# Graph attention over 6144 nodes: the adjacency turned by transposing DMAs, masks two bytes apart, each AND in two halves

## The chip, the cores and the metric

The kernel runs on one core of one Trainium2 chip. The metric is the device time of an execution in microseconds. A core has TensorE (PE, with its weight loads apart as PEld), VectorE (DVE), ScalarE (ACT), GpSimd (POOL), SyncE (SP, which here issues nearly all DMAs) and 16 DMA engines.

## The reference

One layer of graph attention with 8 heads, then a residual and a LayerNorm:

```python
h = jnp.einsum('ni,hif->hnf', x, W)            # x (6144, 512), W (8, 512, 64)
s1 = jnp.einsum('hnf,hf->hn', h, a1)
s2 = jnp.einsum('hnf,hf->hn', h, a2)
scores = jax.nn.leaky_relu(s1[:, :, None] + s2[:, None, :], negative_slope=0.2)
scores = jnp.where(adj[None] > 0, scores, -9e15)
att = jax.nn.softmax(scores, axis=-1)
out = jnp.einsum('hnm,hmf->hnf', att, h)       # elu(out), heads side by side
x = _layernorm(x + elu(out))
```

adj is an int32 matrix of 6144 by 6144 zeros and ones, symmetric and with a full diagonal.

## The kernel before

The exponential of a leaky ReLU of s1[i] + s2[j] is a product of a factor of i and a factor of j, with one pair of factors where the sum is positive and another where it is not. So the attention is two masked sums over j for each i, of rows V that hold exp(s2) h and exp(s2) in two f16 parts (a high and a low one, REG = 130 columns). A mask says for each pair whether adj is set and which sign the sum has. Masks are bytes of fp8 and are TensorE's stationary operand: a matmul takes 128 j by 128 i of a mask and 130 columns of V.

The work is cut into NB = 6 blocks of 1024 nodes i (IBT = 8 tiles of 128), 8 heads in each, so 48 heads in all, and each head into NSEG = 6 segments of SEG = 8 tiles of 128 nodes j. One segment q goes so:

- ScalarE (six tiles) and VectorE (two tiles) compare s1 with s2 and write a mask cmp8 of 8 tiles by 1024 bytes (L536, L825), four buffers deep.
- take_positive on VectorE (L838) ANDs it, as int32 words, with the transposed adjacency adjt: the positive mask. take_negative (L846) XORs that with adjt: the negative mask, two buffers deep.
- TensorE runs 128 matmuls, 8 tiles j by 8 tiles i by two signs (L1184). Between segments 0 and 5 the order is all positive, then all negative.

At the end of a head low_parts on ScalarE (L620) and join on VectorE (L879) take the sums from PSUM, before TensorE may write these banks again. weigh, divide and elu follow (L890 to L907), and the rows go to HBM. Earlier blocks get their LayerNorm one tile at a time during later heads: VectorE takes statistics (L922 to L928), POOL works out the root in small steps (L1287 to L1303), ScalarE normalises (L645). The order in which these rows are taken in is a table, LN_AT, in segments.

The adjacency comes in units of 1024 nodes i by 256 nodes j, UNITS = 24 in a block. SP loads a unit as int32 (1 MB), VectorE casts it to bytes (L733), and TensorE turns it: 16 matmuls with the unit as weights and a small matrix mpack (L1094) pack four bytes of different j-rows into a 4-byte number in PSUM, which ScalarE copies out as int32 (L527 in the first block, L532 later). The factor by which the numbers are scaled (ROW_SCALE) is taken back in ac (L790). The first block goes straight into adjt. Units of later blocks are turned during the block before, three a head (UPH), stored to HBM (adjt_scratch), and in the last head of a block reload fetches them, a segment (four units) at a time.

Before the main loop stands a front of two phases. In the x phase TensorE transposes 48 tiles of x (L1105), multiplies for the scores (L1115) and turns these (L1125). In the h phase it computes h (L1157, 8 matmuls a tile as the records count them), and ScalarE and VectorE make V (L583 to L589, L801 to L814), which goes to HBM and back. Eight units are turned in the x phase, sixteen in the h phase (early_unit, late_unit). SP's queue is in order, and so are the others.

At L1184 a mask is read byte after byte; at L890 the two sums of a head are multiplied by ac.

Of the kernel before, what the change touches and what calls it, by code (L numbers as in the profile page):

```python
# [5 lines left out]
P = 128  # L6
F32, F16, BF16, F8 = mybir.dt.float32, mybir.dt.float16, mybir.dt.bfloat16, mybir.dt.float8e4
I32, I8, U8 = mybir.dt.int32, mybir.dt.int8, mybir.dt.uint8
# [3 lines left out]
ONE_F8 = 0x38  # L12
# [9 lines left out]
IBT = 8  # L22
SEG = 8
PER_BANK = 3


BYTE = (2.0 ** 6, 2.0 ** 14, 2.0 ** 22, 2.0 ** 29)
ROW_SCALE = (0.5, 8.0)

ACT_TILES = (0, 1, 2, 3, 4, 5)  # L30
DVE_TILES = (6, 7)
# [10 lines left out]
XR = 8  # L42


def bass_gat(nc, x, adj, W, a1, a2, out):
# [16 lines left out]
    adjt_d = nc.dram_tensor("adjt_scratch", [(NB - 1) * UNITS, P, 2 * IB], U8, kind="Internal").ap()  # L62
# [6 lines left out]
    with ctx:  # L69
# [29 lines left out]
        cmp_i8 = [c.bitcast(I8) for c in cmp8]  # L99
        cmp32 = [c.bitcast(I32) for c in cmp8]  # L100
        neg32 = [c.bitcast(I32) for c in neg8]
        posf = [c.bitcast(F8) for c in cmp8]
        negf = [c.bitcast(F8) for c in neg8]
# [13 lines left out]
        adj_f8 = sb("adj_f8", [P, IBT, 2 * P], U8)  # L117
# [29 lines left out]
        u_, t2_, t3_, s1r = (zf(1536 * k, NH * NT) for k in range(4))  # L147
# [4 lines left out]
        adj_st = [z[:, 4096 + 2048 * k:6144 + 2048 * k] for k in range(2)]  # L152
# [16 lines left out]
        mpack = sb("mpack", [P, P // 4], BF16)  # L169
        at_row = sb("at_row", [P, 32], F32)  # L170
        r32 = sb("r32", [P, P // 4], F32)
        rs = sb("rs", [P, 1], F32)
# [53 lines left out]
        ac_ready = sem("ac_ready")  # L226
# [10 lines left out]
        adj_turned = sem("adj_turned")  # L237
        adj_evac = sem("adj_evac")
# [52 lines left out]
        g_s2_turned = sem("g_s2_turned")  # L291
        g_s2_copied = sem("g_s2_copied")
        g_s2_stored = sem("g_s2_stored")
# [19 lines left out]
        x_r = x.rearrange("(t p) f -> t p f", p=P)  # L313
        out_r = out.rearrange("(t p) f -> t p f", p=P)
# [18 lines left out]

        EARLY = 8

        def early_unit(t):
            return (t - 14) // 4 if t >= 14 and t % 4 == 2 and (t - 14) // 4 < EARLY else None

# [9 lines left out]
        LAST_EVEN = EARLIER - 6  # L348
        LN_AT = [(i + NH + 1) * NSEG + 4 for i in range(LAST_EVEN + 1)]
        LN_AT += [LN_AT[LAST_EVEN] + 23 * k // 5 for k in range(1, 6)]  # L350
# [3 lines left out]
        LN_STORE = {q + (6 if i < LAST_EVEN else 5): i for i, q in enumerate(LN_AT)}  # L354
# [3 lines left out]
        def _(sp):  # L358
# [7 lines left out]
            def load_x(t):  # L366
                if t >= XR:
                    sp.wait_ge(x_turned, t - XR + 1)
                    sp.wait_ge(x_normed, t - XR + 1)
                sp.dma_start(xs[:, t % XR], x_r[t]).then_inc(x_loaded[t % XR], 16)  # L370

            for t in range(NT):
# [4 lines left out]
                if k is not None:  # L377
                    load_unit(k + 2)
            load_unit(EARLY + 1)
# [3 lines left out]
            sp.wait_ge(s1_stored, 16)  # L383
# [9 lines left out]
            for t in range(NT):  # L393
# [6 lines left out]
                if k is not None:  # L400
                    load_unit(k + 2)
                if t % (2 * SEG) == 2 * SEG - 1:
                    for e in range(2):
                        sp.wait_ge(v_stored[e], (t + 1) // 4 * 16)
                    load_v(0, t // (2 * SEG))

# [22 lines left out]
            def store_unit(m):  # L429
                sp.wait_ge(adj_evac, UNITS + m + 1)  # L430
                sp.dma_start(adjt_d[m], adj_st[m % 2]).then_inc(adj_stored[m % 2], 16)

            def reload(b, s):
                sp.wait_ge(neg_done, ((b - 1) * NH + NH - 1) * NSEG + s + 1)
                for e in range(2):
                    sp.wait_ge(adj_stored[e], ((b - 1) * UNITS + 4 * s + 4) // 2 * 16)
                m = (b - 1) * UNITS + 4 * s
                sp.dma_start(adjt[:, s * RB:(s + 1) * RB].rearrange("p (u i) -> p u i", u=4),
                             adjt_d[m:m + 4].rearrange("u p i -> p u i")).then_inc(adjt_loaded[s], 16)

            def load_s1(n):
                if n >= 2:
                    sp.wait_ge(cmp_act, (n - 1) * NSEG)
# [889 lines left out]
```

## Time and profile before

| | us |
|---|---|
| median of three runs | 2463.09 (2460.55 to 2465.24) |
| the profiled execution, its own time | 2461.44 |
| its span, first to last instruction | 2459.3 |
| busy: TensorE | 2410.1 |
| busy: weight loads | 2270.1 |
| busy: VectorE | 2275.7 |
| busy: ScalarE | 2180.9 |
| busy: POOL | 718.9 |

The span and the profile's times belong to one execution. Busy time of an engine is an average over the whole span; the front (to about 290 us) and the main loop have different limits. The mean granted clock of TensorE was 0.993 of its full 2.4 GHz.

### The profile page before, as it was taken

The numbers are of one execution on the slowest core, as the hardware profiler recorded it, in microseconds if no ns is written. First come the engines' busy times: TensorE is split into PE (matmuls) and PEld (weight loads), VectorE is DVE, ScalarE is ACT, GpSimd is POOL, SyncE is SP. The second block draws the span as 40 slices with busy tenths as digits, with TensorE's granted clock in tenths as the row PEclk, the third lists the DMA queues.
The fourth block names the chain that finished last, engine by engine and source line by source line (L and its number), as shares of the span: only waits on it lengthen the run. The fifth ranks groups of instructions, "written<-read, shape, count | busy, mean of one in ns | idle before, by whom it ended". The sixth has DMA issues, their size and how long they took to land.

```text
span 2459.3 us, 88294 instructions
## 1 busy us (share of the span) xinstructions
PE 2410.1 (98%) x39896; PEld 2270.1 (92%) x39896; DVE 2275.7 (93%) x2181; ACT 2180.9 (89%) x2649; POOL 718.9 (29%) x695
## 2 busy tenths in 40 slices
PE   7999999999999999999999999999999999999996
PEld 3444699999999999999999999999999999999996
DVE  5577899999999999999999999999999999999897
ACT  3398898989989999999999999999999999999895
POOL 0000000000022352443533534435335244253552
PEclk9999999999999999999999999999999999999998
DMA  8488855545756557765567665567655656423221
GB/s 259 155 254 270 289 182 173 192 157 203 264 170 216 196 186 251 252 207 198 169 217 258 223 216 191 193 211 255 234 187 180 215 196 241 172 75 144 89 89 45
DMA packets 308426, 484.20 MB, mean 197 GB/s; under 512 B 56904, under 2 KB 228936, under 8 KB 289608
## 3 DMA queue, kind: packets, MB, share of 16 engines
q1 hardware_dynamic: 303600, 476.95, 56.9%
q8 instruction: 315, 5.16, 0.9%
q10 hardware_dynamic: 4448, 1.57, 0.3%
q14 instruction: 63, 0.52, 0.1%
HBM read 398.20 MB, written 80.28 MB: 195 GB/s over the span
## 4 chain that ended last, share of the span: by engine, by line
PE 91%; DVE 3%; ACT 2%; DMA 1%; issue 1%; POOL 1%; ACTq 0%; SPq 0%; DVEq 0%; POOLq 0%
PE ps L1184 83%; PE ps L1157 4%; PE ps L1094 2%; PE ps L1115 2%; ACT shared L536 1%; DMA adj_in<-in_adj_dram 0%; ACT z L583 0%; DMA shared<-in_L_gnn_W_dram 0%; PE ps L1105 0%; DMA v_scratch<-shared 0%; DVE shared L838 0%; ACTq L548 0%; ACT shared L583 0%; DVE shared L814 0%; DVE shared L825 0%
## 5 line engine op out<-in xcount | busy, mean ns | idle before, releaser
L1184 PE MATMUL ps<-shared 128*128 128x130 f16 x36864 | 2122.5, 220 | 4.6 <-DVE z L879 4.6
L1184 PEld LDWEIGHTS ps<-shared 128*128 128x128 fp8e4 x36864 | 2103.6, 97 | 4.9 <-DVE shared L838 4.5
L536 ACT ACTIVATE shared<-z,n 128x1024 int8<-128x1024 f32 x864 | 916.1, 1139 | 0.0
L536 ACT ACTIVATE shared<-s1b,n 128x1024 int8<-128x1024 f32 x852 | 904.0, 1140 | 6.6 <-DMA v_scratch<-shared 6.6
L838 DVE TENSOR_TENSOR shared<-shared,adjt 128x2048 int32<-128x2048 int32 x288 | 657.5, 2283 | 59.6 <-ACT shared L536 59.6
L846 DVE TENSOR_TENSOR shared<-shared,adjt 128x2048 int32<-128x2048 int32 x288 | 656.9, 2281 | 3.9 <-PE ps L1184 3.9
L1287 POOL TENSOR_SCALAR lt<-lmv 128x1 f32<-128x1 f32 x40 | 99.3, 2484 | 1552.3 <-DVE lmv L928 1552.3
L825 DVE TENSOR_SCALAR shared<-s1b,sc 128x1024 int8<-128x1024 f32 x300 | 210.9, 743 | 0.0
L825 DVE TENSOR_SCALAR shared<-z,sc 128x1024 int8<-128x1024 f32 x288 | 202.7, 745 | 0.0
L733 DVE TENSOR_SCALAR adj_f<-adj_in 128x2048 uint8<-128x2048 int32 x144 | 175.6, 1219 | 25.8 <-DMA adj_in<-in_adj_dram 25.8
L620 ACT ACTIVATE z<-ps 128x585 f32<-128x585 f32 x96 | 63.2, 659 | 143.5 <-PE ps L1184 143.5
L1157 PE MATMUL ps<-shared 128*128 128x512 f32 x384 | 169.3, 596 | 1.1 <-ACT z L583 1.1
L1295 POOL TENSOR_TENSOR lt<-lt 128x1 f32<-128x1 f32 x120 | 163.8, 1365 | 9.4
L1157 PEld LDWEIGHTS ps<-shared 128*128 128x128 f32 x384 | 71.5, 190 | 85.3 <-issue 83.2
L1297 POOL TENSOR_SCALAR lt<-lt 128x1 f32<-128x1 f32 x120 | 133.4, 1111 | 10.5
L1299 POOL TENSOR_TENSOR lscale<-lscale,lt 128x1 f32<-128x1 f32 x120 | 117.7, 981 | 10.0
L1293 POOL TENSOR_TENSOR lt<-lscale 128x1 f32<-128x1 f32 x120 | 95.8, 798 | 9.6
L879 DVE TENSOR_TENSOR z<-ps,z 128x585 f32<-128x585 f32 x96 | 72.8, 759 | 17.6 <-ACT z L620 17.4
L1094 PEld LDWEIGHTS ps<-mpack,adj_f 128*128 128x128 fp8e4 x2304 | 73.3, 96 | 16.0 <-issue 8.9
L1094 PE MATMUL ps<-mpack,adj_f 128*128 128x32 bf16 x2304 | 79.9, 176 | 5.7 <-DVE adj_f L733 5.5
L532 ACT CAST z<-ps 128x512 int32<-128x512 f32 x120 | 68.2, 568 | 0.0
L890 DVE TENSOR_TENSOR z<-z,ac 128x1040 f32<-128x1040 f32 (+1 forms) x49 | 59.4, 1211 | 0.1
(116 smaller groups left out, 886.6 us busy)
## 6 DMA issues: line engine op xcount, KB each, us to landing
shared<-v_scratch SPq DMA_DIRECT2D x144, 1040.0 KB, 8.8
adj_in<-in_adj_dram SPq DMA_DIRECT2D x144, 1024.0 KB, 6.8
adjt_scratch<-z SPq DMA_DIRECT2D x120, 256.0 KB, 6.8
adjt<-adjt_scratch SPq DMA_DIRECT2D x30, 1024.0 KB, 10.4
v_scratch<-z SPq DMA_DIRECT2D x12, 1040.0 KB, 6.4
z<-in_x_dram SPq DMA_DIRECT2D x48, 256.0 KB, 5.6
s1b<-negs_scratch SPq DMA_DIRECT2D x24, 512.0 KB, 6.4
z<-negs_scratch SPq DMA_DIRECT2D x24, 512.0 KB, 6.5
```

The source lines that it names most:

```text
L536: return act.activation(cmp_i8[(n * NSEG + s) % 4][:, c * IB:(c + 1) * IB], s1b[n % 2], ACT.Sign, bias=n2[:, h, s * SEG + c:s * SEG + c + 1])
L733: dve.tensor_scalar(adj_f8[:, :, :], adj_in[:, g % 2], 0.0, float(ONE_F8), ALU.is_gt, ALU.mult).then_inc(adj_cast, 1)
L825: i = dve.tensor_scalar(cmp_i8[q % 4][:, c * IB:(c + 1) * IB], s1b[n % 2], sc[:, NH + h, s * SEG + c:s * SEG + c + 1], -1.0, ALU.is_lt, AL ...
L838: dve.tensor_tensor(cmp32[q % 4], cmp32[q % 4], adjt32[:, s * SW:(s + 1) * SW], ALU.bitwise_and).then_inc(pos_done, 1)
L846: dve.tensor_tensor(neg32[s % 2], cmp32[q % 4], adjt32[:, s * SW:(s + 1) * SW], ALU.bitwise_xor).then_inc(neg_done, 1)
L1094: i = pe.matmul(ps[:, 6 + parity, at:at + 32], f8[:, t, c * P:(c + 1) * P], mpack[:, :], start=True, stop=True)
L1157: i = pe.matmul(ps[:, 2 + t % 4], xT[:, t, c], Wsb[:, c], start=(c == 0), stop=(c == KC - 1))
L1184: return pe.matmul(ps[:, r // PER_BANK, at:at + REG], m[:, c * IB + t * P:c * IB + (t + 1) * P], V[hp][:, s * SEG + c, sg], start=first, s ...
L1287: pool.tensor_scalar(v, lmv[:, 1:2], EPS, None, ALU.add).then_inc(ln_step, 1)
L1295: pool.tensor_tensor(rr, rr, half, ALU.mult).then_inc(ln_step, 1)
L1297: pool.tensor_scalar(rr, rr, 1.5, None, ALU.add).then_inc(ln_step, 1)
L1299: pool.tensor_tensor(r, r, rr, ALU.mult).then_inc(ln_step, 1)
```

## The change

The turn of the adjacency leaves TensorE and ScalarE. VectorE's cast writes into one of two byte buffers, SP stores the unit to HBM (adj8_scratch, rows of 256 bytes, 256 KB), and a transposing DMA of two-byte elements brings it to adjt: partition p then holds j = 2p and j = 2p + 1 of a pair in neighbouring bytes. This holds for all six blocks, the first too. In the last head of a block reload issues four such DMAs a segment.

Bytes of a pair lie side by side in adjt, so they do in the masks: the compares write and TensorE reads with a byte step of two (pairs). x is loaded in the same order of rows (x_pairs), and the scores are turned twice, once in each order (L1125 becomes two transposes a tile). mpack, ROW_SCALE and the multiplication at L790 go. s2 also goes to HBM beside s1.

take_positive becomes two ANDs of four tiles each; the first waits for ScalarE's tiles of the first four alone, and TensorE starts a middle segment on the first half. ScalarE takes 38 tiles a head in place of 36, VectorE 10 in place of 12. The LayerNorm rows of the last block are taken in from an earlier segment on and are all normalised five segments after their statistics.

```diff
-ACT_TILES = (0, 1, 2, 3, 4, 5)
-DVE_TILES = (6, 7)
+ACT_TILES = ((0, 1, 2, 3, 4, 5, 6), (0, 1, 2, 4, 5, 6), (0, 1, 2, 4, 5, 6), (0, 1, 2, 4, 5, 6),
+             (0, 1, 2, 3, 4, 5, 6), (0, 1, 2, 4, 5, 6))
+DVE_TILES = ((7,), (3, 7), (3, 7), (3, 7), (7,), (3, 7))
+HALF = SEG // 2
...
-    adjt_d = nc.dram_tensor("adjt_scratch", [(NB - 1) * UNITS, P, 2 * IB], U8, kind="Internal").ap()
+    a8_d = nc.dram_tensor("adj8_scratch", [NB * UNITS, IB, 2 * P], U8, kind="Internal").ap()
...
+        adjt16 = adjt[:, :].bitcast(U16)
+        def pairs(area):
+            return area.rearrange("p (q i e) -> p q e i", q=SEG // 2, e=2)
...
+        x_pairs = x.rearrange("(q p e) f -> q e p f", p=P, e=2)
+        a8_rows = a8_d.rearrange("u (t p) j -> u p t j", p=P)
...
+            return (t - 11) // 4 if t >= 11 and t % 4 == 3 and (t - 11) // 4 <= EARLY else None
...
-        LAST_EVEN = EARLIER - 6
+        LAST_EVEN = EARLIER - 9
-        LN_LOAD = {q - 4: i for i, q in enumerate(LN_AT)}
+        LN_LOAD = {q - 3: i for i, q in enumerate(LN_AT)}
-        LN_NORM = {q + (5 if i < LAST_EVEN else 4): i for i, q in enumerate(LN_AT)}
+        LN_NORM = {q + 5: i for i, q in enumerate(LN_AT)}
...
+            def store_unit(g):
+                sp.wait_ge(adj_cast, g + 1)
+                sp.dma_start(a8_rows[g], adj_f8[:, g % 2]).then_inc(adj_stored[g % 2], 16)
+            def turn_unit(g):
+                b, k = g // UNITS, g % UNITS
+                for e in range(2):
+                    sp.wait_ge(adj_stored[e], (g + 2 - e) // 2 * 16)
+                sp.dma_start_transpose(adjt16[:, k * IB:(k + 1) * IB], a8_d[g].bitcast(U16)
+                                       ).then_inc(adjt_loaded[k // 4], 16)
+            def step(k):
+                load_unit(k + 2)
+                store_unit(k)
...
+                if k:
+                    turn_unit(k - 1)
...
             def reload(b, s):
                 sp.wait_ge(neg_done, ((b - 1) * NH + NH - 1) * NSEG + s + 1)
...
+                for g in range(b * UNITS + 4 * s, b * UNITS + 4 * s + 4):
+                    turn_unit(g)
...
             def cast_unit(g):
                 dve.wait_ge(adj_loaded[g % 2], (g // 2 + 1) * 16)
-                if g:
-                    dve.wait_ge(adj_turned, g)
+                if g >= 2:
+                    dve.wait_ge(adj_stored[g % 2], g // 2 * 16)
...
+                for k in range(2):
+                    dve.wait_ge(cmp_act, 2 * q + k + 1)
+                    words = slice(k * SW // 2, (k + 1) * SW // 2)
+                    dve.tensor_tensor(cmp32[q % 4][:, words], cmp32[q % 4][:, words],
+                                      adjt32[:, s * SW + k * SW // 2:s * SW + (k + 1) * SW // 2], ALU.bitwise_and
+                                      ).then_inc(pos_done, 1)
...
+                    pe.transpose(ps[:, t // (NT // 2), at:at + 2 * NH], sT[0:2 * NH, t * P:(t + 1) * P],
+                                 id32[0:2 * NH, 0:2 * NH])
+                    m = pe.transpose(ps[:, 6 + t // (NT // 2), at:at + 2 * NH],
+                                     sT[0:2 * NH, q + t % 2:q + 2 * P:2], id32[0:2 * NH, 0:2 * NH])
...
-                        return pe.matmul(ps[:, r // PER_BANK, at:at + REG], m[:, c * IB + t * P:c * IB + (t + 1) * P],
+                        return pe.matmul(ps[:, r // PER_BANK, at:at + REG], m[:, c // 2, c % 2, t * P:(t + 1) * P],
...
+                                if sg == 0 and c == HALF:
+                                    pe.wait_ge(pos_done, 2 * q + 2)
```

## Rows read from the trace of the kernel before

**Rows 1.** The page: busy time, and the chain that ended last, by engine and line.
```profile
PE 2410.1 (98%) x39896; PEld 2270.1 (92%) x39896; DVE 2275.7 (93%) x2181; ACT 2180.9 (89%) x2649; POOL 718.9 (29%) x695
...
PE 91%; DVE 3%; ACT 2%; DMA 1%; issue 1%; POOL 1%; ACTq 0%; SPq 0%; DVEq 0%; POOLq 0%
```

**Rows 2.** The chain in order of time: start us, length us, what.
```profile
1222.04 14.68 PE ps L1184 x256
...
1266.94 14.68 PE ps L1184 x256
...
2074.75 0.39 PE ps L1094 x16
2075.14 182.16 PE ps L1184 x3200
```

**Rows 3.** Stage table, 400 us of the main loop.
```profile
core 0: us, PE busy (x) PEld busy (x) DVE busy (x) ACT busy (x) POOL busy (x), PEclk, DMA share, GB/s
...
1200.00:1600.00 400.00, 400.00 (x7275) 400.00 (x7273) 391.77 (x340) 374.15 (x393) 165.89 (x153) 1.00 0.62 212
```

**Rows 4.** Groups by line on VectorE: shapes, count, busy us, mean ns, idle before.
```profile
L838 DVE TENSOR_TENSOR shared<-shared,adjt 128x2048 int32<-128x2048 int32 x288 | 657.5, 2283 | 59.6 <-ACT shared L536 59.6
...
L922 DVE TENSOR_TENSOR shared<-shared 128x512 f32<-128x512 f32 x40 | 27.3, 684 | 0.0
...
L781 DVE TENSOR_SCALAR z<-z 128x384 f16<-128x384 f32 x2 | 1.9, 1126 | 0.0
...
L778 DVE TENSOR_SCALAR z<-z 128x384 f32<-128x384 f32 x2 | 0.6, 351 | 0.0
```

**Rows 5.** Instructions in time, VectorE and ScalarE, one head: start, length, idle before.
```profile
1222.13 1.40 DVE L825 TENSOR_SCALAR shared<-z,sc 128x1024 int8<-128x1024 f32 x2
1223.45 2.28 DVE L846 TENSOR_TENSOR shared<-shared,adjt 128x2048 int32<-128x2048 int32 x1
1225.66 2.28 DVE L838 TENSOR_TENSOR shared<-shared,adjt 128x2048 int32<-128x2048 int32 x1
...
1234.75 2.29 DVE L838 TENSOR_TENSOR shared<-shared,adjt 128x2048 int32<-128x2048 int32 x1 [0.81 <-ACT shared L536]
...
1257.35 2.27 DVE L838 TENSOR_TENSOR shared<-shared,adjt 128x2048 int32<-128x2048 int32 x1
...
1232.06 0.57 ACT L532 CAST z<-ps 128x512 int32<-128x512 f32 x1
1232.52 5.31 ACT L536 ACTIVATE shared<-z,n 128x1024 int8<-128x1024 f32 x5
...
1258.25 10.51 ACT L536 ACTIVATE shared<-s1b,n 128x1024 int8<-128x1024 f32 x10
```

**Rows 6.** DMA issues: count, KB each, median us from issue to landing.
```profile
adjt<-adjt_scratch SPq DMA_DIRECT2D x30, 1024.0 KB, 10.4
...
elu_scratch<-z SPq DMA_DIRECT2D x40, 256.0 KB, 4.0
...
out_dram<-shared SPq DMA_DIRECT2D x40, 256.0 KB, 8.9
```

**Rows 7.** The front: stage table (x phase, h phase), and four score transposes in time.
```profile
27.00:85.00 58.00, 54.78 (x328) 24.72 (x328) 32.62 (x77) 23.85 (x44) 0.00 (x0) 0.97 0.80 258
130.00:280.00 150.00, 150.00 (x544) 68.69 (x543) 118.61 (x205) 134.39 (x449) 0.00 (x0) 1.00 0.86 265
...
99.95 0.41 PE L1125 MATMUL ps<-id,adjt 16*128 16x16 f32 x4
```

**Rows 8.** TensorE's waits from 291 us on: us in total, times, longest.
```profile
PE ps L1184 <- DVE z L879: 4.6, 2, 4.4
PE ps L1094 <- DVE adj_f L733: 3.0, 1, 3.0
```

More of the change, by code:

```diff
@@ L146, in bass_gat @@
         dtab = z[:, 15488:15488 + NT * NH * 8].bitcast(F16).rearrange("p (t h s l) -> p t h s l", t=NT, h=NH, s=2)
-        u_, t2_, t3_, s1r = (zf(1536 * k, NH * NT) for k in range(4))
+        u_, t2_, t3_ = (zf(1536 * k, NH * NT) for k in range(3))
         t1_ = zf(8320, NH * NT)
@@ L405, in _ @@
                     load_v(0, t // (2 * SEG))
+            turn_unit(UNITS - 1)
             def load_y():
@@ L459, in _ @@
                         load_y()
+                    if s == NSEG - 1 and 0 < n <= EARLIER:
+                        store_elu(n - 1)
                     if n * NSEG + s in LN_STORE:
@@ L472, in _ @@
                         reload(b, NSEG - 1)
-                    if s == NSEG - 1 and 0 < n <= EARLIER:
-                        store_elu(n - 1)
-            for q in range(NQ, NQ + 6):
-                if q in LN_STORE:
-                    store_rows(LN_STORE[q])
             by_act = by_dve = 0
@@ L815, in low_halves, with compare @@
                                              vhf[g], ALU.mult, ALU.add).then_inc(lo_made, 1)
-            def compare(n, s, tiles=DVE_TILES, last=True):
+            def compare(n, s, tiles=None, last=True):
                 h = n % NH
@@ L1084, in _ @@
         def _(pe):
-            def turn_unit(g, parity):
-                pe.wait_ge(adj_cast, g + 1)
-                if g >= 2:
-                    pe.wait_ge(adj_evac, g - 1)
-                f8 = adj_f8[:, :, :].bitcast(F8)
-                for c in range(2):
-                    for t in range(IBT):
-                        at = c * 256 + t * 32
-                        i = pe.matmul(ps[:, 6 + parity, at:at + 32], f8[:, t, c * P:(c + 1) * P], mpack[:, :],
-                                      start=True, stop=True)
-                i.then_inc(adj_turned, 1)
             pe.wait_ge(ident_made, 1)
@@ L1212, in head @@
                     i.then_inc(seg_used, 1)
-                    g = UNITS + n * UPH + s // 2
-                    if s % 2 == 0 and g < NB * UNITS:
-                        turn_unit(g, g % 2)
             for n in range(NHEADS):
@@ L1232, in path @@
                 pe.wait_ge(g_h_made, NT * 2)
-                n2_ = sc[:, NH:2 * NH, :].rearrange("p h t -> p (h t)")
-                for c in range(NH * NT // P):
-                    i = pe.transpose(ps[:, 0, c * P:(c + 1) * P], n2_[:, c * P:(c + 1) * P], id32[:, :])
-                i.then_inc(g_s2_turned, 1)
-                pe.wait_ge(g_s2_copied, 1)
+                pe.wait_ge(pool_made, 2)
                 with pe.Fori(0, NT * NH) as n:
```

180 lines of the change are left out of this document (55 added, 125 removed).

## The prediction

> **What bounds the kernel now.** I read the page's first part and its chain of what ended last [rows 1]: TensorE is busy for 98% of the span, and of the chain 91% is TensorE, nearly all of it in the attention matmuls L1184 [rows 2], against 3% for VectorE and 2% for ScalarE. The chain in order of time [rows 2] gives the steady rhythm: the same piece returns after 1266.94 - 1222.04 = 44.90 us, which is one head. Between pieces of 256 matmuls stand 0.39 us of L1094, the adjacency turn; where no turn is left the chain runs 3200 matmuls in 182.16 us. The stage table [rows 3] tells how near the others are: in 400 us of the middle VectorE works 391.77 and ScalarE 374.15. Per head of 44.90 us that is 43.98 and 42.00. So TensorE sets the time, but nothing it gives up is worth more than 0.92 us a head unless VectorE also gets lighter. This is the heart of the case. The landings and the front stages are in [rows 6, 7], the two real stalls of TensorE in [rows 8].
>
> **The change, part by part**
>
> *Turns leave TensorE.* A head carries three units (UPH) up to head 39, so 120 units at 0.39 us [rows 2] leave the main loop: 46.8 us. A head becomes 44.90 - 1.17 = 43.73 us, if the others keep up.
>
> *ScalarE.* It loses three PSUM copies L532 (start to start 0.46 us) and gains two compares a head (38 in place of 36). Ten compares took 10.51 us, so one is 1.04 us start to start [rows 5]. 42.00 + 2.08 - 1.38 = 42.7 us a head: 1.0 below 43.73.
>
> *VectorE.* It loses two compares a head: two of them lead by 1.32 us [rows 5], so 1.32 leaves. Each AND becomes two halves. The 128x2048 AND takes 2283 ns and a 128x512 tensor_tensor 684 [rows 4], a slope of 1.04 ns an element, so a half takes about 1217 ns. The next instruction starts 0.07 us before the recorded end (2.28 long, next after 2.21 [rows 5]), so two halves are 2.29 us against 2.21: 0.08 more, six times a head 0.5. Bounds of this term are 0 and the full fixed part of 0.15 a segment, 0.9 a head; I take 0.5, since the halves follow each other as the other instructions do. 43.98 - 1.32 + 0.5 = 43.2 us a head, 0.5 below 43.73. With 0.9 it is 43.6, still below. The second half waits for ScalarE's last tiles. Queued behind that wait are the join, the next compares and the XOR, on which TensorE waits; but the only idle time of VectorE in a head now is 0.81 us at segment 2, behind ScalarE [rows 5], and there the first half can start before all tiles are done. I add nothing. TensorE waits for a first half instead of a whole AND; as VectorE runs about a segment ahead, that gives nothing either.
>
> *Masks with a byte step of two.* Weight loads: a turn of 16 loads and 16 short matmuls lasts 0.39 us [rows 2], so a packed load takes at most 24 ns beside a step of 182160/3200 = 56.9 ns. Twice the load would be 49 ns and stays hidden. No row has a strided byte load; the bounds are nothing and four times (98 ns, 41 more on 36864 matmuls, 1.5 ms). I take nothing. The Trainium skill (TensorE: Matmul & The Clock Gate, "Weight-path perf modes") lets the fast load read its columns packed or strided with steps up to 1,024 elements, and would also make this nothing; no row here shows it. Mask writes: VectorE wrote 384 elements of 4 bytes side by side in 351 ns and 384 f16 elements far apart (64 bytes, from the table's layout) in 1126 [rows 4]. So a wide step costs 2 ns an element, while steps of 1 byte (the masks now) and 4 bytes cost nothing extra. A step of 2 lies between these, and I take nothing; the upper bound is the 2 ns.
>
> *DMA in the main loop.* The store of a unit is as large as before (256 KB), in 256-byte pieces instead of 2 KB. The ELU store has this size and these pieces and lands in 4.0 us [rows 6], so nothing. It is issued behind the wait for the cast on which SP waited anyhow for the next adjacency load (L363). The reload of 1024 KB, landing in 10.4 us [rows 6], becomes four transposing DMAs, 24 per block boundary. Their cost is on no row. They may start when the first XOR of the last head is done (1225.66 in the phase of [rows 5]) and the last four are wanted by the AND of segment 5 in the next head (1257.35 + 43.73): 75 us for 24, so 3.1 us each is free. From below, 2.6 us (a quarter of 10.4); from above, 8.9 us (the slowest 256 KB row) one after another. I take the low end, since DMAs of this queue overlap now (SP issues several before one lands), and add 0.
>
> *The front.* In the x phase two PE transposes of scores replace one: 48 more at (0.41 us for four, 0.09 each [rows 7]) 4.2 us, minus eight turns of 0.39, 3.1. Net +1.1. In the h phase TensorE has no gap for 150 us [rows 7] and loses 16 turns: -6.2. But every unit of the first block now goes to HBM and back, 0.5 MB more each. The DMA share is 0.80 at 258 GB/s in the x phase and 0.86 at 265 in the h phase. Some 14 units in the h phase add 7.3 MB (+49 GB/s): 0.86 x 314/265 = 1.02. Eight in the x phase add 4.2 MB in 58 us (+72): 0.80 x 330/258 = 1.02. Both stages just fill. The h phase then takes 150 x 1.02 = 153 in place of 144, and the x phase 59 in place of 58. So DMA gives back 9 us in the first and covers the 1.1 in the second; the front nets +3 +1 = +4. Bounds: DMA term 0 (net -5) to all 12.6 MB at 265 GB/s exposed, 47 us (net +42). Smaller ones cancel: one more PSUM read of scores, and the removed L790 and L761.
>
> *Two stalls.* TensorE waited 3.0 us at the start of the main loop, with a turn behind a cast, and 4.4 us near 2300, when a LayerNorm row late on POOL held ScalarE [rows 8]. The turn is gone (-3.0), and the rows are normalised one segment later after their statistics and begin earlier (-4.4). The tail after the last matmul keeps its length; its queue is the same.
>
> **Sum.** 2461.4 (profiled run, span 2459.3) - 46.8 - 3.0 - 4.4 + 4 = 2411.2. The median is 1.65 above the profiled run: 2413 us.
>
> **The rivals**
>
> 1. *Same direction, half kept.* VectorE and ScalarE, at 98.8% and 97.6% of 43.73, lose small waits (a late adjacency load behind transposes, the second half's wait), and the head settles near 44.3; the front is DMA bound and costs 20. 0.6 x 40 + 16 = 40 more: 2453; with half of either 2430. For it: three engines within 1 us of each other, DMA at 0.86 before the addition. Against: VectorE runs a segment ahead, and can absorb single waits. 18%.
> 2. *Slower: the transposes are serial.* It decides from 3.1 us a unit. At 4.0 us (the quickest 256 KB row) the 24 take 96 us against 75, 21 us five times: 2518. At 8.9 us, 214 against 75: 3110. For it: nothing in the trace shows one. 8%. The Trainium skill (VectorE: DVE Perf Modes, "The three transpose paths") lists 1309 ns for 128x128 through DMA against 390 on TensorE; eight such blocks would be 10.5 us a unit and this rival in full, near 3300 us. The Trainium skill elsewhere (DMA: Bandwidth & Descriptors, "Latency and other measured facts") give 261 GB/s for a larger one, 1.0 us a unit, and then it never binds. No row here chooses.
> 3. *Slower: the byte step slows the mask writes.* ScalarE binds from 27 ns a compare (1.0 us over 38) and eats the gain at 58 ns. At 0.1 us: 46.5 us a head, (46.5 - 43.73) x 48 = 133: 2546. 5%.
> 4. *Slower: strided weight loads leave the shadow.* Gain is gone at 1.5 ns a matmul; at 60 ns, 3.1 x 36864 = 114: 2527. 3%.
> 5. *Nothing changes:* VectorE at 44.9. 3%.
>
> **How the numbers follow.** The likeliest case has 63%, with its own range 2398 to 2430: the front from -5 to +15, VectorE's halves from 0 to 0.9 a head. With rival 1, 81% lie between 2397 and 2458. The three slower rivals hold 16%, nothing changed 3%; 0.2%, about 5 us, is what a measurement can tell from no change. Faster 0.81, same 0.03, slower 0.16.
>
> **What would show it.** Right: L1094 gone, a head of 43.7 us in the chain, L1184's 256 in 14.5, compares still near 743 and 1140 ns, the AND 576 times at 1.2 us, no idle before it behind a DMA at block boundaries, the main loop starting within some 5 us of now. Wrong: compare durations up, a chain through VectorE or DMA in the middle, a transposing DMA that lands in more than 3.1 us one by one, an x or h phase with gaps on TensorE.

## The result

The changed kernel is slower: 2481.7 us, median of 5 runs (2477.51 to 2486.53), against 2460.55 for the kernel before (5 runs on the same chip, 2459.61 to 2465.24). The ratio is 1.0083, 95% interval 1.0064 to 1.0101. The prediction was 2413 us, between 2397 and 2458. Its sign is wrong.

The span of the profiled execution grew from 2459.3 to 2479.9 us. The page of the changed kernel, first busy times, then the chain by engine and the start of the chain by line, answers to [rows 1]:

```profile
PE 2374.5 (96%) x37640; PEld 2224.1 (90%) x37640; DVE 2248.0 (91%) x2374; ACT 2210.2 (89%) x2600; POOL 707.6 (29%) x688
...
PE 76%; DMA 5%; SPq 4%; DVE 4%; ACT 3%; issue 2%; DVEq 0%; ACTq 0%
```

The page is of one execution of 2481.7 us. TensorE has 36 us less to do, and yet ends later. Its share of the chain fell from 91% to 76%. DMA and SPq, SP's queue of issues, are new in it. Four times divide the loss, all read as starts and ends of instructions: the first attention matmul, the first join of head 0 (the VectorE addition that takes a finished half out of PSUM), the last attention matmul, and the end.

| stretch, us | before | after | difference |
|---|---|---|---|
| start to first attention matmul | 280.5 | 302.3 | +21.7 |
| to the first join | 48.4 | 55.2 | +6.8 |
| to the last matmul | 2110.7 | 2103.1 | -7.6 |
| tail | 19.7 | 19.4 | -0.3 |

The sum is +20.6, the difference of the spans. The prediction had +4 for the first and about -54 for the second and third together.

The groups by line (busy us, mean ns, idle before and what ended it) answer to [rows 4]. L819 is the AND in halves, L828 the XOR, L536 ScalarE's compare, L806 VectorE's, L1145 the attention matmul, and L903 the addition of a LayerNorm row:

```profile
L1145 PE MATMUL ps<-shared 128*128 128x130 f16 x36864 | 2110.8, 220 | 47.4 <-DVE shared L828 40.0
...
L536 ACT ACTIVATE shared<-z,n 128x1024 int8<-128x1024 f32 x912 | 960.0, 1139 | 0.0
...
L819 DVE TENSOR_TENSOR shared<-shared,adjt 128x1024 int32<-128x1024 int32 x576 | 685.1, 1220 | 27.4 <-ACT shared L536 12.1
...
L828 DVE TENSOR_TENSOR shared<-shared,adjt 128x2048 int32<-128x2048 int32 x288 | 658.9, 2288 | 16.8 <-PE ps L1145 15.7
...
L806 DVE TENSOR_SCALAR shared<-s1b,sc 128x1024 int8<-128x1024 f32 x253 | 181.0, 752 | 0.0
...
L903 DVE TENSOR_TENSOR shared<-shared 128x512 f32<-128x512 f32 x40 | 27.5, 688 | 46.8 <-DMA shared<-elu_scratch 46.8
```

The arithmetic is what was forecast: masks with a byte step of two cost ScalarE nothing and VectorE 8 ns a compare, and a half AND takes 1220 ns (forecast: about 1217). Two things are new. L903 stood idle 46.8 us behind a load of rows, where [rows 4] show 0.0. And TensorE waited 40.0 us for the XOR, which no row of before has. The chain in order of time, at the second block boundary, shows how they hang together:

```profile
1039.76 10.90 DMA adj_scratch<-adj_f
1050.66 0.96 SPq L377
...
1051.71 1.98 SPq L377
...
1053.78 1.25 SPq L377
...
1055.13 0.52 SPq L448
...
1055.70 4.12 DMA shared<-elu_scratch
...
1059.84 0.70 DVE shared L903
...
1065.57 2.21 DVE shared L828
...
1067.92 9.25 PE ps L1145 x128
```

L377 is the transposing DMA, L448 and L449 the loads of a LayerNorm row. Read it from below: TensorE waits 10.4 us for an XOR, the XOR for what stands before it on VectorE, VectorE 13.87 us for the row, and the row was issued late because SP was busy with transposing DMAs. The first piece is not a cause: the store issued at 1039.76 is of unit 72, and the transposing DMAs behind it bring units 68 to 71. The chain takes the last semaphore event inside a long issue for the one that was waited for. SP's own timeline there (start, length with the issue's hold of the queue, count):

```profile
1003.59 17.72 SPq L377 DMA_TRANSPOSE adjt<-adj_scratch  x8
...
1025.17 10.70 SPq L377 DMA_TRANSPOSE adjt<-adj_scratch  x4
...
1041.32 13.71 SPq L377 DMA_TRANSPOSE adjt<-adj_scratch  x4
1055.13 0.52 SPq L448 DMA_DIRECT2D shared<-in_x_dram  x1
```

What makes these issues long is read in experiment 7. The row's load stands behind all of them in this in-order queue, and so does what the row hides. VectorE there, first the XOR that frees the last segment:

```profile
1007.52 2.29 DVE L828 TENSOR_TENSOR shared<-shared,adjt 128x2048 int32<-128x2048 int32 x1
...
1043.69 2.29 DVE L828 TENSOR_TENSOR shared<-shared,adjt 128x2048 int32<-128x2048 int32 x1
1059.84 0.69 DVE L903 TENSOR_TENSOR shared<-shared 128x512 f32<-128x512 f32 x1 [13.87 <-DMA shared<-elu_scratch]
...
1061.41 2.36 DVE L819 TENSOR_TENSOR shared<-shared,adjt 128x1024 int32<-128x1024 int32 x2
```

With a row on time VectorE would have come to this AND 1.57 us after the XOR's end, at 1047.5. The AND reads what the last four transposing DMAs bring, and the last of them, issued at 1053.78, lands 3.3 us later, at 1057.1. So the adjacency itself was 9.6 us late, and the wait for the row covers it. At the next three boundaries it was 8.2, 9.7 and 4.0 us late; at the first, where no row is loaded, the AND waited for 9.93 us.

A stall costs more than its idle time. After the 10.4 us TensorE's first 128 matmuls take 9.25 us, where 7.3 is usual; the granted clock was 0.54 there, near the lower of its two levels (1.2 GHz):

```profile
1067.90:1072.00 4.10, 4.08 (x41) 4.10 (x42) 4.10 (x6) 0.00 (x0) 3.77 (x5) 0.54 1.06 365
```

The stage table (PE, PEld, DVE, ACT, POOL busy, clock, DMA share, GB/s) for the x phase, the h phase and the 76 us of the same boundary, from the first transposing DMA to the landing of the last, answers to [rows 7]:

```profile
27.00:85.00 58.00, 50.75 (x216) 22.55 (x216) 31.94 (x76) 17.86 (x32) 0.00 (x0) 0.94 1.01 275
130.00:280.00 150.00, 138.41 (x309) 58.63 (x308) 107.80 (x183) 112.83 (x394) 0.00 (x0) 0.98 0.98 265
...
981.00:1057.00 76.00, 76.00 (x1341) 76.00 (x1339) 64.39 (x63) 74.94 (x77) 16.39 (x17) 1.00 1.12 228
```

The DMA engines are full in all three. In the h phase they move 265 GB/s, no more than before at a share of 0.86. At the boundary they move 228 GB/s at 1.12. The kernel before in 90 us that hold its plain reload of the same block (964 to 1027):

```profile
960.00:1050.00 90.00, 90.00 (x1639) 90.00 (x1637) 88.15 (x77) 84.23 (x89) 35.40 (x35) 1.00 0.77 266
```

### The profile page after: what moved, and what is told of

The parts are those of the page before. It is cut to its first block, busy times and chain, and to the rows that moved or that the text cites. A ratio compares the mean times of both kernels' runs of the same rounds, so it can differ in the third digit from the quotient of the medians.

```text
span 2479.9 us, 83900 instructions
## 1 busy us (share of the span) xinstructions
PE 2374.5 (96%) x37640; PEld 2224.1 (90%) x37640; DVE 2248.0 (91%) x2374; ACT 2210.2 (89%) x2600; POOL 707.6 (29%) x688
## 3 DMA queue, kind: packets, MB, share of 16 engines
q10 hardware_dynamic: 4448, 1.57, 0.3%
## 4 chain that ended last, share of the span: by engine, by line
PE 76%; DMA 5%; SPq 4%; DVE 4%; ACT 3%; issue 2%; DVEq 0%; ACTq 0%
PE ps L1145 76%; SPq L377 3%; DMA adj_scratch<-adj_f 3%; ACT shared L536 2%; DVE shared L828 1%; DMA v_scratch<-shared 1%; DVE shared L819 1%; DMA v_scratch<-adjt 1%; DMA v_scratch<-z 1%; DMA shared<-elu_scratch 1%; DVE shared L806 0%; DVE adj_f L719 0%; SPq L371 0%; ACT shared L581 0%; DVE z L795 0%
## 5 line engine op out<-in xcount | busy, mean ns | idle before, releaser
L1145 PE MATMUL ps<-shared 128*128 128x130 f16 x36864 | 2110.8, 220 | 47.4 <-DVE shared L828 40.0
L1145 PEld LDWEIGHTS ps<-shared 128*128 128x128 fp8e4 x36864 | 2108.2, 98 | 50.5 <-issue 40.2
L536 ACT ACTIVATE shared<-z,n 128x1024 int8<-128x1024 f32 x912 | 960.0, 1139 | 0.0
L536 ACT ACTIVATE shared<-s1b,n 128x1024 int8<-128x1024 f32 x899 | 946.6, 1139 | 9.7 <-DMA v_scratch<-shared 9.7
L819 DVE TENSOR_TENSOR shared<-shared,adjt 128x1024 int32<-128x1024 int32 x576 | 685.1, 1220 | 27.4 <-ACT shared L536 12.1
L828 DVE TENSOR_TENSOR shared<-shared,adjt 128x2048 int32<-128x2048 int32 x288 | 658.9, 2288 | 16.8 <-PE ps L1145 15.7
L1234 POOL TENSOR_SCALAR lt<-lmv 128x1 f32<-128x1 f32 x40 | 43.7, 1093 | 1531.2 <-DVE lmv L909 1531.2
L806 DVE TENSOR_SCALAR shared<-s1b,sc 128x1024 int8<-128x1024 f32 x253 | 181.0, 752 | 0.0
L806 DVE TENSOR_SCALAR shared<-z,sc 128x1024 int8<-128x1024 f32 x240 | 171.8, 752 | 0.0
L1242 POOL TENSOR_TENSOR lt<-lt 128x1 f32<-128x1 f32 x120 | 132.6, 1105 | 9.4
L1240 POOL TENSOR_TENSOR lt<-lscale 128x1 f32<-128x1 f32 x120 | 129.2, 1077 | 9.6
L1244 POOL TENSOR_SCALAR lt<-lt 128x1 f32<-128x1 f32 x120 | 116.1, 968 | 10.5
L1236 POOL TENSOR_SCALAR lt<-lt 128x1 f32<-128x1 f32 x40 | 75.2, 1881 | 3.3
L903 DVE TENSOR_TENSOR shared<-shared 128x512 f32<-128x512 f32 x40 | 27.5, 688 | 46.8 <-DMA shared<-elu_scratch 46.8
L1250 POOL TENSOR_SCALAR lshift<-lshift 128x1 f32<-128x1 f32 x40 | 61.4, 1536 | 3.5
```

The costliest lines, as they stand in the source:

```text
L536: return act.activation(cmp_i8[(n * NSEG + s) % 4][:, c // 2, c % 2], s1b[n % 2], ACT.Sign, bias=n2[:, h, s * SEG + c:s * SEG + c + 1])
L806: i = dve.tensor_scalar(cmp_i8[q % 4][:, c // 2, c % 2], s1b[n % 2], sc[:, NH + h, s * SEG + c:s * SEG + c + 1], -1.0, ALU.is_lt, ALU.mult)
L819: dve.tensor_tensor(cmp32[q % 4][:, words], cmp32[q % 4][:, words], adjt32[:, s * SW + k * SW // 2:s * SW + (k + 1) * SW // 2], ALU.bitwis ...
L828: dve.tensor_tensor(neg32[s % 2], cmp32[q % 4], adjt32[:, s * SW:(s + 1) * SW], ALU.bitwise_xor).then_inc(neg_done, 1)
L1145: return pe.matmul(ps[:, r // PER_BANK, at:at + REG], m[:, c // 2, c % 2, t * P:(t + 1) * P], V[hp][:, s * SEG + c, sg], start=first, stop ...
L1236: pool.tensor_scalar(half, v, -0.5, None, ALU.mult).then_inc(ln_step, 1)
```

## Experiments

Runs are given as a median and as a ratio to the kernel before, run on the same chip, with its 95% interval.

**1. No transposing DMA at all, and none in the first block**

```
-  sp.dma_start_transpose(adjt16[:, k*IB:(k+1)*IB], a8_d[g].bitcast(U16))
+  sp.dma_start(adjt[:, k*2*IB:(k+1)*2*IB].rearrange("p (t j) -> p t j", t=IBT), a8_rows[g])
```

The second kernel does it only for `g < UNITS`. Both leave out the turn of what they copy so, and their output is not the layer's; they serve for the time alone.

> All 144 transposing DMAs become plain DMAs of the same 256 KB with the same 256-byte pieces, at the same place of SP's queue (the adjacency then isn't transposed, so the masks are of other pairs). Theory H (a transposing DMA holds SP's queue until the DMAs issued before it are through, and everything issued after it comes late): the front's 22 us, the slow first head and the stalls at block boundaries go; 2405 to 2420 us. Theory X (the transposing itself takes much time of the DMA engines): the same time. Theory B (the extra traffic of the first block's units and its short pieces fill the DMA engines): the front stays some 20 us longer than before the change, 2430 us or more, and only part of the boundary stalls goes.

> Only the first block's 24 transposing DMAs become plain ones (its adjacency isn't transposed); the 120 of the block boundaries stay. Theories H and X: the start of the main loop comes back by about 22 us and the first head by about 10, boundaries stay as they are: 2445 to 2455 us. Theory B: no change, within 6 us of 2482.

With all plain: 2434.14 us, 0.9887 (0.9871 to 0.9904). With the front alone: 2474.84 us, 1.0066 (1.0049 to 1.0082). So the transposing DMAs cost some 48 us against plain ones of the same bytes, 7 of it by those of the front and the rest in the main loop. The first lies in the range of theory B; 7 us for the front were in neither range of the second. Of the all-plain kernel, the h phase and the boundary in the stage table:

```profile
130.00:280.00 150.00, 143.32 (x327) 61.33 (x328) 114.85 (x196) 120.42 (x415) 0.00 (x0) 1.00 1.00 288
...
963.00:1032.00 69.00, 69.00 (x1217) 69.00 (x1215) 64.53 (x63) 67.94 (x70) 16.39 (x17) 1.00 1.00 265
```

With shares of 1.0 and more in both, the engines move 288 GB/s where the changed kernel moved 265, and 265 where it moved 228. The first attention matmul starts at 291.27. In the changed kernel it was 302.26, and in two other kernels with the same front (experiments 3 and 7) 306.3 and 309.0. So 11 to 18 us of the front come from the kind of DMA, and 10.7 (to 280.53) do not.

**2. Order of issue**

Transposes ahead of the loads and stores, in the front's step and at boundaries; and a variant with the store ahead of both in the front:

```
 def step(k):
+    if k: turn_unit(k - 1)
     load_unit(k + 2)
     store_unit(k)
...
 for s in range(NSEG):
+    if h == NH - 1 and b < NB - 1 and s < NSEG - 1: reload(b + 1, s)
     ...load_v, load_s1, store_elu, load_rows, load_unit, store_unit...
```

> Nothing is taken away: in each step of the front SP issues the transposing DMA of the last unit before the load and the store of this step, and at the block boundaries before the loads of that segment. Theory H: fewer DMAs are in flight ahead of each transposing DMA, so it holds the queue for 1.3 to 3 us in place of 6.4 in the front; 2440 to 2465 us. Theories X and B: the engines have the same work, within 6 us of 2482.

> As e2_turn_first, but in each step of the front SP issues the store of a unit first, then the transposing DMA, then the 1 MB load. The store no longer lands behind the load (VectorE waited 28 to 41 us in the front for such stores). Theory F: the engines have the same work, so the front stays as it is, 2450 to 2458 us. Theory W (it is the cast's wait for the store that sets the front): 10 us or more less, 2440 to 2445.

2454.31 us, 0.9968 (0.9958 to 0.9979), and 2459.05 us, 0.999 (0.9981 to 1.0). TensorE's waits for the XOR fall from 40.0 to 14.6 and 14.4 us: the order is worth about 27 us at the boundaries. At the second boundary the last transposing DMA now lands at 1036.3, before VectorE wants it, and only the row is late, by 5.6 us. In the front the order is worth nothing, and that is the telling part. The issues of the first block (shortest/median/longest length in ns), of the changed kernel, then of the first of these two, and the start of its main loop:

```profile
L377 SPq DMA_TRANSPOSE adjt<-adj_scratch x24: 1159/6254/7395, 41.8 to 326.9; - x24
```

```profile
L377 SPq DMA_TRANSPOSE adjt<-adj_scratch x24: 1160/1200/5143, 40.5 to 329.9; - x24
...
304.32 7.17 PE L1145 MATMUL ps<-shared 128*128 128x130 f16 x120
```

The length fell from 6.3 us to 1.2 (median), yet the first attention matmul came at 304.32, no earlier than without the edit (302.3 to 309.0). In the front the place in SP's queue is not what is short, nor is the cast's wait for the store (main loop from 307.21 in the variant). Experiments 4 and 5 ask whether the DMA engines are.

**3. The row load a segment earlier**

```
-LN_LOAD = {q - 3: i for i, q in enumerate(LN_AT)}
+LN_LOAD = {q - (4 if i <= LAST_EVEN else 3): i for i, q in enumerate(LN_AT)}
```

> The LayerNorm rows of the evenly spaced part are loaded four segments before their statistics again, not three, which puts this load ahead of the last four transposing DMAs of a boundary in SP's queue. Theory H: at three or four boundaries VectorE no longer waits for the row (46.8 us in four waits in the changed kernel), TensorE's stalls of about 10 us there go, 25 to 35 us less: 2447 to 2457 us. If the stall is the landing of the masks' adjacency and not the row: no change, within 6 us of 2482.

2481.58 us, 1.0075 (1.0057 to 1.0094): no change. That is what was expected if the adjacency is late and not the row alone, and the trace bears it out. At the second boundary the row is issued 11 us earlier, ahead of the last four transposing DMAs, and VectorE doesn't wait for it; it waits for what these bring, first SP, then VectorE:

```profile
1043.69 0.37 SPq L448 DMA_DIRECT2D shared<-in_x_dram  x1
...
1047.53 11.85 SPq L377 DMA_TRANSPOSE adjt<-adj_scratch  x4
```

```profile
1061.51 2.36 DVE L819 TENSOR_TENSOR shared<-shared,adjt 128x1024 int32<-128x1024 int32 x2 [8.47 <-DMA adjt<-adj_scratch]
```

Over the kernel VectorE's waits for rows fall from 46.8 to 10.2 us, its idle time before the ANDs rises from 27.4 to 60.3, and TensorE still waits 34.4 us for the XOR. So it is the transposing DMAs' own landing that makes a boundary late; the row was second in line.

**4. More bytes in the front**

Each unit of the first block is stored a second time (6.3 MB more, to a spare place), and the cast waits for both.

```
+ if g < UNITS:
+     sp.dma_start(spare_rows[g], adj_f8[:, g % 2]).then_inc(spare_stored[g % 2], 16)
```

> The changed kernel with every unit of the first block stored to HBM a second time, into a spare tensor (6.3 MB more in the front, no engine does more). Theory F (the front is bound by the DMA engines, whose share is 0.98 to 1.08 there): the main loop starts some 15 to 22 us later, 2497 to 2505 us. Theory H for the front (SP's held queue sets it, the engines have room): at most 3 us later, 2482 to 2486.

2512.01 us, 1.0194 (1.0173 to 1.0214): 30 us over the changed kernel, and the first attention matmul at 327.43, 25 us later. At the 265 GB/s of the h phase 6.3 MB are 24 us, so the front is bound by DMA, with no slack left. The run gives SP 24 more issues too; that their place in the queue is not what counts is shown by experiment 2.

**5. Fewer bytes in the front**

The first block never goes to HBM: its units are transposed from SBUF to SBUF. The main loop has the order of experiment 2.

```
+ if g < UNITS:
+     sp.dma_start_transpose(adjt16[:, k*IB:(k+1)*IB].rearrange("p (t i) -> p t i", t=IBT),
+                            adj_f8[:, g % 2].rearrange("p t j -> p (t j)").bitcast(U16))
```

> On the order of e2_turn_first at the boundaries, the first block's units are transposed from SBUF to SBUF, with no store to HBM and no read from it (12.6 MB less HBM traffic). Theory F: the front loses 6.3 MB of stores and the waits for them; its main loop starts 10 to 20 us earlier than in e2_turn_first, 2434 to 2445 us. If what costs in the front is the transposing in the engines and not the traffic: within 5 us of 2454.

2432.93 us, 0.9877 (0.986 to 0.9894). TensorE is busy 144.33 of 150 us in the h phase (138.41 in the changed kernel), and the first attention matmul is back at 280.62.

**6. The rows by ScalarE's queue, and the AND whole**

Both on the kernel of experiment 5. The first moves the row loads from SP to ScalarE, two segments ahead of their use; the second gives each segment one AND.

```
+ act.wait_ge(ln_stored[i % 2], i // 2 * 16)
+ act.dma_start(lx[i % 2], x_r[i]).then_inc(ln_loaded, 16)
...
- for k in range(2): ...half ANDs, pos_done + 1 each
+ dve.wait_ge(cmp_act, 2 * q + 2)
+ dve.tensor_tensor(cmp32[q % 4], cmp32[q % 4], adjt32[:, s*SW:(s+1)*SW], ALU.bitwise_and).then_inc(pos_done, 2)
```

> The kernel with the first block transposed in SBUF, with one thing moved: the LayerNorm row loads are issued on ScalarE's DMA queue, two segments ahead of their use, instead of on SP's queue behind the held transposing DMAs. Theory A (what is left of TensorE's idle time at block boundaries, about 15 us in that kernel, comes from row loads that stand behind transposing DMAs in SP's queue): the waits on VectorE's XOR fall from 15 to under 6 us and the time to about 2424 (2419 to 2429). Rival B (the row loads are late because the DMA engines themselves are held by the transposing DMAs, whichever queue issues): no change, 2430 to 2436. Rival C (ScalarE, with two more waits and two issues a head, falls behind): 2438 or more.

> The kernel with the first block transposed in SBUF, with each segment's AND made whole again, as before the change: it waits for all eight mask tiles. It prices the halves. The prediction has them at +0.08 us a segment, 0.5 a head, on an engine 0.5 below the bound: theory A, they cost and give nothing that TensorE sees: within 4 us of 2433. Rival B (halves cost VectorE its slack, so stalls are caught up later): one AND is faster, 2420 to 2428. Rival C (halves let VectorE start before ScalarE's last tiles): one AND is slower, 2438 to 2450, with VectorE idle ahead of the AND behind ScalarE's compare.

The first: 2484.16 us, 1.0085 (1.0071 to 1.0099), 51 us worse, by the way of rival C but for a reason that it did not name. ScalarE must know that the row's buffer has been stored, and that store still stands in SP's queue behind the transposing DMAs. The chain, then ScalarE:

```profile
988.56 6.22 DMA out_dram<-shared
```

```profile
995.90 1.15 ACT L531 ACTIVATE shared<-s1b,n 128x1024 int8<-128x1024 f32 x1 [12.12 <-issue]
```

So it doesn't decide between its theories A and B; it shows that a queue can't be got round by halves. The second: 2438.7 us, 0.9903 (0.989 to 0.9917), 5.8 us above the kernel with halves, with intervals that just touch. The whole AND waits for ScalarE's last tiles 110 times:

```profile
DVE shared L826 <- ACT shared L542: 64.3, 110, 5.5
```

With halves this wait is 10.6 us in 22 times. That is rival C, at the low end of its range; as the intervals touch, the halves are worth 0 to 6 us or a little more.

**7. One transposing DMA for four units**

The bytes, the order and the destination stay; four DMAs of 256 KB become one of 1 MB. First on the kernel of experiment 5 (main loop only, 30 in place of 120), then on the changed kernel itself: at the boundaries only, and at last in the first block too (6 in place of 24).

```
- for g in range(b * UNITS + 4 * s, b * UNITS + 4 * s + 4):
-     turn_unit(g)
+ sp.dma_start_transpose(adjt16[:, 4*s*IB:4*(s+1)*IB],
+                        a8_d[g:g + 4].rearrange("u i j -> (u i) j").bitcast(U16))
```

> The kernel with the first block transposed in SBUF, with the four transposing DMAs of a segment at block boundaries made one of four times the size: 30 in the main loop instead of 120, the same bytes. Theory A (the hold of SP's sequencer is mostly a wait for the queue to drain, once for each run of transposing DMAs, plus a part that goes by size): the hold of a group stays what it is, near 10 us for four units, and the time stays within 4 us of 2433. Rival B (a fixed part of about 1.2 us for each DMA): the hold of a group of four falls towards 1.2 to 3 us and the time to 2420 to 2428. Rival C (a larger one moves fewer bytes a second): the landing grows beyond 20 us, the AND at the start of a block waits for it, and the time is 2445 or more.

> The changed kernel as it is, with one thing altered: at block boundaries one transposing DMA of four units in place of four of one, 30 in place of 120 in the main loop, the same bytes, the same order of issue. The first block keeps its 24 single ones. Theory A (of the 35 to 40 us that TensorE idles at the boundaries, most is the hold of SP's queue by the number of transposing DMAs, with everything issued behind them late): it comes back here too, waits on VectorE's XOR from 40 to under 15 us, time about 2450 (2442 to 2458). Rival B (the gain of 24 us seen on the kernel with the first block in SBUF belonged to that kernel's order, transposes ahead of the loads; here the loads ahead still hold each of them): 2465 to 2482.

> As the last kernel, and the first block's 24 transposing DMAs also made six of four units. Theory A (the front loses by bytes, that is by the extra store and read of each unit, and by what a transposing DMA moves a second whatever its size): the main loop starts near 302 us as before, the time is that of the last kernel within 5 us. Rival B (small transposing DMAs are what lowers the front's throughput from 288 to 265 GB/s, as they hold the queue in front of x, V and adjacency transfers): the h phase moves 280 GB/s or more, the main loop starts near 291 us, as with plain copies, and the time is 8 to 12 us under the last kernel's. Rival C (waiting for four units before the first is turned makes the last segment late): up to 8 us slower.

| kernel | us | ratio (95%) |
|---|---|---|
| experiment 5 with large ones | 2408.95 | 0.9783 (0.977 to 0.9797) |
| changed kernel, large at boundaries | 2442.29 | 0.9929 (0.9917 to 0.9941) |
| changed kernel, large everywhere | 2426.46 | 0.9859 (0.9845 to 0.9873) |

The number of transposing DMAs costs 39.4 us at the boundaries (2481.7 - 2442.3) and 15.8 in the front (2442.3 - 2426.5), where plain copies in the front alone gave 7. Together 55.2, where plain copies gave 47.6: all of the loss by transposing DMAs comes back. The profiled execution of the second kernel is one of 2449.05 us (its six lie between 2440.26 and 2449.28), and its front, which the edit leaves alone, ended at 308.98; its main loop from the first join on is 39.8 us shorter than in the changed kernel. There TensorE's wait for the XOR and VectorE's for the row are:

```profile
PE ps L1152 <- DVE shared L835: 4.0, 3, 2.5
...
L910 DVE TENSOR_TENSOR shared<-shared 128x512 f32<-128x512 f32 x40 | 27.4, 686 | 9.6 <-DMA shared<-elu_scratch 9.6
```

From 400 us on TensorE's waits sum to 37.7 us in the changed kernel and to 5.0 here; most of the other 7 of the 39.8 us is the low clock behind each stall. Of the kernel with large ones everywhere, the h phase and the boundary:

```profile
130.00:280.00 150.00, 139.81 (x317) 59.53 (x315) 111.40 (x191) 115.43 (x397) 0.00 (x0) 0.99 1.05 289
...
961.00:1027.00 66.00, 66.00 (x1164) 66.00 (x1162) 64.25 (x63) 64.94 (x67) 16.39 (x17) 1.00 1.13 267
```

289 and 267 GB/s, as with plain copies (288 and 265), and 265 and 228 with the small ones. The first attention matmul starts at 291.35, as with plain copies. The holds tell how. One boundary of the changed kernel, then of the one with large ones there:

```profile
624.26 18.00 SPq L377 DMA_TRANSPOSE adjt<-adj_scratch  x8
...
644.10 19.86 SPq L377 DMA_TRANSPOSE adjt<-adj_scratch  x8
...
665.88 12.72 SPq L377 DMA_TRANSPOSE adjt<-adj_scratch  x4
...
683.06 11.83 SPq L377 DMA_TRANSPOSE adjt<-adj_scratch  x4
```

```profile
630.86 17.01 SPq L384 DMA_TRANSPOSE adjt<-adj_scratch  x2
...
649.72 15.92 SPq L384 DMA_TRANSPOSE adjt<-adj_scratch  x2
...
667.48 11.16 SPq L384 DMA_TRANSPOSE adjt<-adj_scratch  x1
...
684.08 9.47 SPq L384 DMA_TRANSPOSE adjt<-adj_scratch  x1
```

They sum to 62.4 and 53.6 us, and from the first issue to the end of the last the boundary takes SP 70.6 and 62.7. At the second boundary it takes 73.9 and 63.7, and 64.2 with plain copies. None of this is a wait for VectorE: the XOR that frees the last segment of the second boundary ends at 1009.81, and the four DMAs that fill it are issued from 1041.32 on. (The profile's list of waits puts 23.3 us at the first boundary down to the XOR, because some XOR ends inside so long an issue.)

What the first of a group waits for is, by its times, the adjacency load that stands ahead of it. In the changed kernel that load, issued at 1039.28, lands 10.5 us later, at 1049.75, and the issue of the first transposing DMA ends at 1049.61:

```profile
1041.32 8.29 SPq L377 DMA_TRANSPOSE adjt<-adj_scratch  x1
```

In the first block all 23 that have such a load ahead end 0.06 to 0.21 us before its landing, at the boundaries 17 of 18 (0.04 to 0.25 us), and in experiment 2, which puts the load behind them, those of the first block last 1.2 us. The rest of the group then takes SP another 5.4 us, to 1055.03, at 1.16 us each or more. A large one in this place ends 2.5 us after its load has landed (1044.90 against 1042.41). So a group behind a load costs SP some 3 us less, and SP falls back less: from the XOR that frees a segment to the issue that fills it the second boundary has 8.6 us at the first group and 31.5 at the last with small DMAs, 8.8 and 24.1 with large ones. The last landing is 9.6 us too late for the AND in the one and 1.3 in the other, the row's issue comes at 1045.02 instead of 1055.13, and VectorE's idle time falls from 13.87 to 3.99 us.

The forecast of rival B for the first of the three kernels, a hold of 1.2 to 3 us for a large one, did not come: it is 8 to 11 us behind a load and mostly 4 to 7 otherwise. The gain of 24 us is larger than that rival's all the same.

**8. The LayerNorm schedule alone**

The kernel before, with the changed kernel's times for the LayerNorm rows and its place for the ELU store, and nothing else.

```
-LAST_EVEN = EARLIER - 6
+LAST_EVEN = EARLIER - 9
-LN_NORM = {q + (5 if i < LAST_EVEN else 4): i for i, q in enumerate(LN_AT)}
+LN_NORM = {q + 5: i for i, q in enumerate(LN_AT)}
```

> The kernel before with the LayerNorm schedule of the changed one alone (and the ELU store ahead of the LayerNorm DMAs, which it needs). The prediction's term: TensorE's 4.4 us stall near 2300 us goes, 2456 to 2457 us. Rival: the term is nothing, since the rows come closer together earlier and make another wait; 2460 to 2461.

2452.9 us, 0.9964 (0.995 to 0.9977): 8.8 us gained between the medians. TensorE's wait of [rows 8] fell as forecast, the rest of the gain has no row:

```profile
PE ps L1184 <- DVE z L879: 0.7, 1, 0.7
```

## Why the prediction was wrong, point by point

- **Turns leave TensorE, -46.8:** right. The chain's head is 43.7 us, and where no boundary falls it runs 315.62 us through 5504 matmuls with nothing between. With the large transposing DMAs at the boundaries, the stretch from the first join to the last matmul is 2063.3 us (2427.5 - 364.2). Before it was 2110.7, and the prediction's terms for it (45.6 of the turns, 4.4 of the stall) give 2060.7.
- **ScalarE 42.7 and VectorE 43.2 a head:** right, both below the bound. The halves cost 0.06 us a segment by start to start (forecast 0.08) and gave 0 to 6 us in all (forecast: nothing).
- **Byte step and strided weight loads at nothing:** right (8 ns and 0; weight loads 98 ns against 97, 56.95 ns a matmul). Rivals 3 and 4 fall.
- **Store of units, nothing:** the median landing was 8.7 us, not the 4.0 of the row that it was priced by. No run shows what that alone costs in the main loop.
- **24 transposing DMAs per boundary add 0:** this is the step that failed, with about 39 us. It asked the right question, whether 24 of them land before the AND that reads the last, and its 75 us for that were right to the microsecond (at the second boundary 972.5 to 1047.5). It answered it with 2.6 us each, because DMAs of this queue overlap. They took 78 to 85 us a boundary (there 84.6, 3.5 a unit), for one that stands behind an adjacency load holds the queue until that load lands, and each other for 1.16 us at least. And it did not name what is queued behind them: V loads, row loads, adjacency loads and stores. The rival "serial" came nearest. It had the right victim and a deciding point of 3.1 us a unit, which 3.5 passed; it was dear, with 21 us a boundary from 4.0 us a unit, where the landing was 4 to 10 us late.
- **The front, +4:** failed, with +21.7 and +6.8 in the first head. The step had seen that both phases just fill (1.02) but took a full phase to move what a share of 1.0 would give at the old mix, 265/0.86 = 308 GB/s. With plain copies they moved 288, with large transposing ones 289, with small ones 265. So capacity by share was overrated, by 7% and by 16%. The upper bound of the range for this term, 42, would have held it; the term was taken at +4.
- **Stalls, -3.0 and -4.4:** the second was worth 8.8 by itself. The first turn's wait is gone, but other waits (2.6, 1.0, 2.0, 2.5 us) took its place: the first head lasts 53 to 56 us in the versions of the changed kernel, with plain copies too (60 with the doubled store), against 48.4. This is 5 to 7 us for which no run here gives the cause.
- **Rival 1** ("half kept, a late adjacency load behind transposes, front DMA bound and costs 20") had the right places; its price at the boundaries was 24 us, where they cost 39.

By the Trainium skill (Advanced Engine Details and Errata, "X-Bar Transpose (TRN2)"), transposing DMAs are as fast as regular ones, about 90% of a copy. No trace here has them alone; the traces have the whole traffic of a stage. With 1 MB each they agree: 289 GB/s against 288. With 256 KB each the traffic reaches 92% in the front and 86% at the boundary (228 of 265), and the measurement decides. The 1309 ns for a 128x128 block, which the prediction took from the Trainium skill (VectorE: DVE Perf Modes, "The three transpose paths"), would by its estimate have been 10.5 us a unit. The 24 of the first boundary hold the queue for 62.4 us, 2.6 a unit, so multiplying it by blocks doesn't hold here. The 261 GB/s beside it is the Trainium skill's figure (DMA: Bandwidth & Descriptors, "Latency and other measured facts") for a layout with a non-contiguous middle dimension, and not, as the prediction has it, for a larger transfer.

What is shown: that the number of transposing DMAs, not their bytes, costs the boundaries 39 us and the front 16 (7 by experiment 1); that putting them ahead of the loads gives 27 of the 39 back; that they land too late for the AND, and rows behind them too; that the front is DMA bound. What is not shown: why a transposing DMA is held by the load ahead of it, and why the front moves fewer bytes a second with small ones.

## What to carry to other kernels

Price a new DMA by three things: when it lands, how long it holds the queue that issues it, with the loads that stand ahead of it there, and what stands behind it. Here the hold made the last ones themselves late, and a row behind them later still. When a wait is taken away and nothing gets faster, look at what it hid. Make transposing DMAs few and large: the same bytes in a quarter of the number turned a loss of 0.8% into a gain of 1.4%, and with the first block kept in SBUF into 2.2% (2408.95 us, the fastest here). A DMA share near 1 is no reserve to be scaled: look for the GB/s that a full stage of this mix really moves.

## What the runs showed that was not expected

- The issue of a transposing DMA of 256 KB lasts 1.16 us at the least. In the first block its median is 6.3 us behind loads in the same queue and 1.2 ahead of them. One of 1 MB lasts 4.1 us at the least in the fastest kernel. One of 256 KB behind a load of 1 MB ends its issue as that load lands.
- The issue of a plain DMA of 256 KB in the same place lasts 0.36 us at the least, but 3.1 in the median of the first block (all-plain kernel), where the DMA engines are full.
- SBUF to SBUF, a unit lands in 9.0 us (median), later than from HBM (8.3), and yet the front gets 22 us back, since neither the store nor the read takes part in the traffic.
- Compares with a byte step of two write as fast as packed ones (1139 ns against 1140 on ScalarE).
